# Order of the jobs of a group, distance of x gathers and stores, and place of the first searches in a sparse attention kernel

### What is the reference?

```python
h = jnp.maximum(_layernorm(x, axis=-1), 0.0)
q = h @ Wq.T + bq;  k = key @ Wk.T + bk;  v = value @ Wv.T + bv
scores = jnp.einsum('nd,md->nm', q, k) / q.shape[0] ** 0.5
s = scores * adj
s = jnp.where(jnp.abs(s) < 1e-05, -1000000000.0, s)
out = x + jnp.einsum('nm,md->nd', jax.nn.softmax(s, axis=-1), v) @ Wm.T + bm
```

### What does the change do?

The jobs of a group come in another order, by slots 4,5,2,16,3,7,6,3 in place of 4,7,16,6,5,3,3,2. The shares of VectorE in the weighted sums (`VECTOR_SLOTS`) go with it. There are eight x tiles in place of seven; the x rows of job j + 4 are gathered in step j (before: j + 3), and the gathers of job j + 2 stand ahead of the store of job j - 3 (before: behind it). The gathers of a job with 16 slots are split around the x gather. The searches of the first steps are distributed otherwise, in twos. The ranking of a group follows the search of its last tile by one step. The value chunks, whose sum TensorE makes at the start, are loaded and summed later. The order of small pieces within a step changes on each engine, and the dense path's test stands ahead of the wait for the last stores. The diff, cut to its core:

```diff
 CAPS = (16, 7, 6, 5, 4, 3, 3, 2)
-ORDER = (4, 1, 0, 2, 3, 5, 6, 7)
+ORDER = (4, 3, 7, 0, 5, 1, 2, 6)
...
 RING = 24
-X_RING = 7
+X_RING = 8
...
 FIRST = 11
 AHEAD = 14
+EARLY_SCANS = ((11,), (12, 13), (14, 15), (16,), (17, 18))
...
-VECTOR_SLOTS = (1, 2, 7, 2, 1, 1, 1, 1)
-LATE_VECTOR_SLOTS = (3, 6, 9, 5, 4, 2, 2, 1)
+VECTOR_SLOTS = (1, 1, 1, 7, 1, 2, 2, 1)
+LATE_VECTOR_SLOTS = (3, 4, 1, 9, 2, 6, 5, 2)
...
-        totals = product[1][:, 0:P]
+        totals = sb("totals", [P, P])
...
         def scans(j):
 
-            return range(FIRST, AHEAD) if j == 0 else range(AHEAD, AHEAD + 2) if j == 1 else range(j + AHEAD, j + AHEAD + 1)
+            return EARLY_SCANS[j] if j < len(EARLY_SCANS) else (j + AHEAD,)
...
         def dense_sync(sp):
             with if_dense(sp):
+                for b in range(X_RING):
+                    sp.wait_ge(out_stored[b], 16 * len(range(b, T, X_RING)))
...
         def rank_step_of(g):
 
-            return g * GROUP + GROUP - AHEAD
+            return next(j for j in range(T) if g * GROUP + GROUP - 1 in scans(j)) + 1
...
+            load_mask(8)
             load_values(0)
+            load_mask(9)
             load_values(1)
-            load_mask(8)
             load_values(2)
-            load_values(3)
-            load_mask(9)
-            load_values(4)
             load_mask(10)
             sp.wait_ge(recorded, 16 * GROUP)
             sp.dma_start(sorted_record[:, 0:GROUP, :], records[0:ROWS, :].rearrange("(i p) k -> p i k", p=P)).then_inc(first_sorted_in, 16)
+            load_values(3)
+            load_mask(11)
+            load_values(4)
             load_values(5)
-            load_mask(11)
+            load_mask(12)
             load_values(6)
-            load_mask(12)
             load_values(7)
             for t in range(13, T):
                 load_mask(t)
+            dense_sync(sp)
             for b in range(X_RING):
                 sp.wait_ge(out_stored[b], 16 * len(range(b, T, X_RING)))
-            dense_sync(sp)
...
-            def gather(j):
+            def gather(j, first=0, end=REST):
                 if j < T:
                     wait_for_sorted(jobs[j].group)
-                    for s in range(jobs[j].cap):
+                    for s in range(jobs[j].cap)[first:end]:
                         gather_slot(jobs[j], s)
...
+            gather_x(3)
             for j in range(T):
+                spread = j + 2 < T and jobs[j + 2].cap == REST
                 make_rstd(j + 1)
+                gather(j + 2, 0, TOP if spread else REST)
+                if spread:
+                    gather_x(j + 4)
+                    gather(j + 2, TOP, REST)
                 for g in range(1, GROUPS):
+                    if j == rank_step_of(g) + 1:
+                        scatter_records(g)
                     if j == rank_step_of(g) + 2:
                         load_sorted(g)
                 store_out(j - 3)
-                gather_x(j + 3)
-                for g in range(1, GROUPS):
-                    if j == rank_step_of(g) + 1:
-                        scatter_records(g)
-                gather(j + 2)
+                if j == rank_step_of(1) + 2:
+                    gather_x(j + 3)
+                if not spread and j != rank_step_of(1) + 1:
+                    gather_x(j + 4)
             store_out(T - 3)
             store_out(T - 2)
             store_out(T - 1)
+            dense_gpsimd(pool)
             for b in range(X_RING):
                 pool.wait_ge(out_stored[b], 16 * len(range(b, T, X_RING)))
-            dense_gpsimd(pool)
...
+            nc.scalar.activation(warm[:, :], half[:, :], ACT.Relu)
...
+            turn_h(1)
             count_nonzero(FIRST)
-            turn_h(1)
...
             for j in range(T):
-                early, last = jobs[j].cap == REST or j <= 1, scans(j)[-1]
+                first, *more = scans(j)
+                early = jobs[j].cap == REST or j <= 2
                 exponentials(j)
                 if not early:
-                    count_nonzero(last)
+                    count_nonzero(first)
                 if j == T - 1:
                     turn_ctx(j - 1)
                 diagonals(j)
+                if j == 0:
+                    make_h(2)
                 turn_h(j + 2)
-                if j == 0:
-                    make_words(FIRST + 1)
-                    count_nonzero(FIRST + 1)
-                    make_words(last)
-                if j == 1:
-                    count_nonzero(AHEAD)
-                    make_words(last)
-                if early:
-                    count_nonzero(last)
-                make_words(last + 1)
-                make_h(j + 3)
+                if early and j > 0:
+                    count_nonzero(first)
+                for t in more:
+                    make_words(t)
+                    count_nonzero(t)
+                make_words(scans(j + 1)[0])
                 if j < T - 1:
                     turn_ctx(j - 1)
+                make_h(j + 3)
             turn_ctx(T - 1)
             dense_scalar(act)
 
...
-            def score_slots(j):
+            def score_slots(j, first=0, end=REST):
                 job = jobs[j]
                 dve.wait_ge(q_made, 2 * j + 2)
-                for s in range(job.cap):
+                for s in range(job.cap)[first:end]:
...
+                spread, searches = jobs[j].cap == REST, j + AHEAD < T
+                ranks = [g for g in range(1, GROUPS) if j == rank_step_of(g)]
+                score_slots(j, 0, TOP)
+                if spread:
+                    for g in ranks:
+                        read_totals(g)
+                score_slots(j, TOP, REST)
                 mask_scores(j)
-                for g in range(1, GROUPS):
-                    if j == rank_step_of(g):
-                        read_totals(g)
-                early, searches = jobs[j].cap == REST or j <= 1, j + AHEAD < T
-                if early or not searches:
-                    if early:
-                        read_out(j - 2)
+                if spread:
+                    read_out(j - 2)
                     add_tail(j - 1)
                     make_weights(j)
-                    if not early:
-                        read_out(j - 2)
-                for t in scans(j)[:-1]:
+                elif j <= 2:
+                    make_weights(j)
+                elif not searches:
+                    add_tail(j - 1)
+                    make_weights(j)
+                    read_out(j - 2)
+                first, *more = scans(j)
+                search(first)
+                if j > 2 and searches and not spread:
+                    make_weights(j)
+                for g in ranks:
+                    if spread:
+                        make_place(g)
+                    else:
+                        read_totals(g)
+                decode(first)
+                for t in more:
                     search(t)
                     decode(t)
-                search(scans(j)[-1])
-                if not early and searches:
-                    make_weights(j)
-                for g in range(1, GROUPS):
-                    if j == rank_step_of(g):
-                        make_place(g)
-                decode(scans(j)[-1])
-                if j == 0:
-                    read_value_sum()
                 for g in range(1, GROUPS):
                     if j == rank_step_of(g) - 1:
                         classify(g)
-                if not early and searches:
+                if searches and not spread:
                     read_out(j - 2)
                     add_tail(j - 1)
+                if not spread:
+                    for g in ranks:
+                        make_place(g)
+                if j == 1:
+                    read_value_sum()
                 if j == T - 3:
                     judge_scans()
             judge()
+            add_tail(T - 1)
             read_out(T - 2)
-            add_tail(T - 1)
-            read_out(T - 1)
             dve.wait_ge(verdict_summed, 1)
             nc.vector.tensor_scalar(verdict_i[:, :], p_verdict, float(P), None, ALU.is_equal).then_inc(verdict_made, 1)
+            read_out(T - 1)
             dense_vector(dve)
...
-            for i in range(J // 2):
+            for i in range(3):
                 sum_values(i)
             pe.wait_ge(products_read, 2 * C + 4)
             turn_h(0)
             multiply_h(0)
             sum_shift(0)
             turn_h(1)
+            for i in range(3, 5):
+                sum_values(i)
             for j in range(T):
+                ranks = [g for g in range(1, GROUPS) if j == rank_step_of(g)]
+                for g in ranks:
+                    pe.wait_ge(q_made, 2 * j + 2)
+                    sum_totals(g)
                 multiply_h(j + 1)
                 if j == 2:
                     pe.wait_ge(products_read, 2 * C + 5)
                 multiply_ctx(j - 2)
                 for g in range(1, GROUPS):
```

(63 more changed lines are left out.)

### What did one profiled run look like?

The page is one execution under the profiler, slowest core; times in us unless marked ns, Lnnn a source line. Parts: engine busy times, 40 slices in busy tenths (PEclk is TensorE's granted clock), DMA queues, the critical chain, the costliest instruction groups (busy, mean ns, idle before and its releaser), DMA issues. The chain is left out here.

```text
span 598.4 us, 6210 instructions
## 1 busy us (share of the span) xinstructions
PE 471.1 (79%) x1446; PEld 237.1 (40%) x1462; DVE 450.2 (75%) x1538; ACT 382.8 (64%) x571; POOL 326.2 (55%) x357
## 2 busy tenths in 40 slices
PE   0096898796289898797898988998969992699970
PEld 0045444343045444343444434453525451355530
DVE  1999856577878997889589978897947567688720
ACT  4989888779739899996498999933325332243110
POOL 1000417565228856778388567786886775587110
PEclk9997799797779999999799999998979996799996
DMA  8999999998928899999488999666266773476000
GB/s 349 412 416 408 404 377 408 408 412 285 383 67 277 295 340 366 395 409 364 135 276 312 345 365 404 244 226 198 54 223 205 261 264 106 138 233 224 38 36 20
DMA packets 45383, 165.77 MB, mean 277 GB/s; under 512 B 13718, under 2 KB 14230, under 8 KB 41248
## 3 DMA queue, kind: packets, MB, share of 16 engines
q0 software_dynamic: 32784, 85.31, 40.7%
q1 hardware_dynamic: 12560, 80.03, 34.4%
HBM read 185.10 MB, written 8.67 MB: 324 GB/s over the span
## 5 line engine op out<-in xcount | busy, mean ns | idle before, releaser
L571 POOL DMA_INDIRECT ring<-in_kv,sorted_record x184 | 190.2, 1034 | 111.1 <-issue 49.3
L1085 PE MATMUL bank<-w_out,ctxT 128*128 128x512 f32 x256 | 123.9, 629 | 46.2 <-ACT ctxT L691 46.2
L1061 PE MATMUL bank<-w_scores,hT 128*128 128x512 f32 x256 | 117.6, 603 | 5.0 <-ACT hT L686 5.0
L846 DVE CUSTOM_DVE_ANT_0 product<-ring,q_t 128x512 f32<-128x512 f32 x184 | 116.8, 692 | 4.9 <-DMA ring<-in_kv,sorted_record 3.8
L657 ACT ACTIVATE words<-mask,one_bias 128x4096 uint8<-128x4096 f32 x28 | 103.8, 3706 | 11.2 <-DMA mask<-in_adj 11.2
L1098 PE MATMUL bank<-ring,diag 128*128 128x512 f32 x188 | 97.0, 657 | 14.5 <-ACT diag L712 14.3
L1085 PEld LDWEIGHTS bank<-w_out,ctxT 128*128 128x128 f32 x256 | 50.0, 201 | 116.1 <-issue 69.2
L666 ACT ACTIVATE mask<-mask 128x4096 uint8<-128x4096 uint32 x26 | 93.8, 3608 | 0.7
L609 POOL DMA_INDIRECT records<-record,place x32 | 34.0, 1062 | 71.0 <-DVE place L822 61.6
L1061 PEld LDWEIGHTS bank<-w_scores,hT 128*128 128x128 f32 x256 | 47.1, 194 | 53.3 <-issue 47.8
L599 POOL DMA_INDIRECT out<-x_t,sorted_record x32 | 37.2, 1164 | 54.4 <-DVE x_t L913 49.8
(11 more groups left out here) (132 smaller groups left out, 597.1 us busy)
## 6 DMA issues: line engine op xcount, KB each, us to landing
mask<-in_adj SPq DMA_DIRECT2D x28, 2048.0 KB, 10.3
ring<-in_adj SPq DMA_DIRECT2D x4, 2048.0 KB, 22.4
ring<-in_kv SPq DMA_DIRECT2D x8, 1024.0 KB, 14.5
ring<-in_kv,sorted_record POOLq DMA_INDIRECT x184, 6.3
ring<-in_wq SPq DMA_DIRECT2D x1, 1024.0 KB, 17.4
ring<-in_wk SPq DMA_DIRECT2D x1, 1024.0 KB, 23.1
ring<-in_wv SPq DMA_DIRECT2D x1, 1024.0 KB, 28.8
ring<-in_wmT SPq DMA_DIRECT2D x1, 1024.0 KB, 29.0
```

The lines of the kernel that those rows point to most:

```text
L571: nc.gpsimd.indirect_dma_start(out=ring[:, position, :], out_offset=None, in_=kv, in_offset=bass.IndirectOffsetOnAxis(ap=sorted_record[:, ...
L846: nc.vector.tensor_tensor_reduce(out=product[s % 2][:, :], in0=ring[:, job.at(s), 0:D], in1=q_t[:, :], scale=INV, scalar=0.0, op0=ALU.mult ...
L1061: nc.tensor.matmul(p_proj[j % 2][:, :], hT[:, c, :], w_scores[:, c, :], start=(c == 0), stop=(c == C - 1))
L1085: nc.tensor.matmul(p_out[:, :], ctxT[:, c, :], w_out[:, c, :], start=(c == 0), stop=False)
```

### What were the times without the change?

| what | value |
|---|---|
| median of 3 runs | 601.04 us (599.51 to 601.18) |
| the profiled execution | 600.08 us, span of its records 598.4 us |
| TensorE busy | 471.1 us (79%) |
| VectorE busy | 450.2 us (75%) |
| ScalarE busy | 382.8 us (64%) |
| GpSimd busy | 326.2 us (55%) |
| DMA, mean over the span | 277 GB/s |

### What did the forecast say?

The prediction took GpSimd's ring waits around the 16-slot job, leaving TensorE dry, as what stretches the groups; 10 + 8 + 8 + 2 = 28 us off 601 gave 573, set at 577, 8 times in 10 between 562 and 592.

### Faster or slower?

Run time went up by 1.1%.

The changed kernel takes 607.25 us (median; 604.15 to 609.86), the kernel before 600.62 on the same chip: a ratio of 1.0111, 95% interval 1.0056 to 1.0166. It is slower by about 1.1%.

A forecast was written before the change was run, and what follows sets the result against it.

The forecast's parts named there:

- The step that failed: GpSimd's ring-slot waits, 40.6 us in six, let TensorE run dry, 11.66 us in the first group, 10.67 in the last.
- the four stretches of its table: Time between 98 and 555 us, taken as four groups of about 114 us each, with no engine busy throughout.
- The slots were counted too small: Around the job of 16, three jobs in hand ask for 21 ring slots, 26 with the next, of 24.
- First group: First group of jobs: about 10 of TensorE's 11.66 us of idle time come back.
- Second group: Second group of jobs: 4 us expected back.
- Third: Third group of jobs: 4 us expected back, with TensorE busy for 101 and VectorE for 99 of 114 us.
- Last group: Last group of jobs: about 8 of TensorE's 10.67 us of idle time come back.
- End: After the last store issue at 585.05: 2 us shorter, the verdict being read before that store lands.
- The rival named in the prediction: Searches in twos and x gather awaiting sorted records: TensorE dry 3 us longer per group, 613 us; slower 0.10.

### Why was the prediction wrong?

The prediction was 577 us, and 607.25 were measured, 1.1% above the kernel before. The main cause of the slower time is the new order of the jobs. Put alone into the kernel before, it made that kernel 2.8% slower (617.35 us); the change with the old order put back took 598.64 us, 0.4% less than before by the medians and 0.9% by the ratio. The rest of the change, with the gathers ahead of the stores and the searches in twos, gains; the order loses more. In the changed kernel the larger part of that loss hangs on one place of the order: with only the job of 7 slots moved one place later it took 597.85 us.

**The step that failed: that the gathers' waits for free ring slots leave TensorE dry and stretch the groups.** The prediction took GpSimd's 40.6 us of such waits for the cause of TensorE's idle times of 11.66 us (first group) and 10.67 (last), and expected 26 us back in the groups. The trace of the kernel before contradicts it. TensorE goes on at 164.67 and at 505.52 us, in both cases when ScalarE has copied its input (`ctxT`), while GpSimd still waits for its ring slots, until 173.96 and 513.37. What held ScalarE stands between, in order of time:

```profile
157.71 3.71 ACT L657 ACTIVATE words<-mask,one_bias 128x4096 uint8<-128x4096 f32 x1 [3.08 <-DMA mask<-in_adj]
...
173.96 1.00 POOL L571 DMA_INDIRECT ring<-in_kv,sorted_record  x1 [20.35 <-DVE ctx_t L905]
...
502.35 0.63 ACT L673 ACTIVATE h_t<-x_t 128x512 f32<-128x512 f32 x1 [11.60 <-DMA x_t<-in_x,sorted_record]
...
513.37 0.99 POOL L571 DMA_INDIRECT ring<-in_kv,sorted_record  x1 [10.35 <-DVE ctx_t L905]
```

In the first group ScalarE waited for a mask, then packed it and made a norm before that copy. In the last it waited for an x gather, which did stand behind the 16 gathers of a job, as the prediction said, but these waited no more than 0.31 us each for anything: it was the issue of the gathers, some 1.3 us each, that took the time. The order alone confirms it: it left 0.3 of 42.8 us of ring waits, TensorE was still dry for 10.84 and 8.17 us in the same two groups, and GpSimd waited at the store instead, 82.1 us where it had waited 49.8. At these two places the ring wait was a symptom: an engine with slack waits wherever its next buffer comes from. The prediction also took the four stretches of its table for the groups, "about 114 us each"; the groups took 143.3, 118.7, 104.6 and 114.1 us, so that table could not show what stretches a group.

**The slots were counted too small.** The prediction counted 16 + 3 + 7 = 26 slots in hand. But GpSimd gathers the job of 7 while VectorE scores the job of 16, and VectorE adds the tail of the job of 2, and so frees its last slot, only after those 16 dot products: 2 + 16 + 3 + 7 = 28 of 24. So the change made new ring waits: 43.4 us after, 42.8 before. And these matter, for between such a wait and the `rstd` of the next job (the reciprocal standard deviation of its norm) GpSimd's program now has the scatters, the store and the x gather, which stood ahead of the gathers in the kernel before (there VectorE waited 2.53 us for the `rstd` behind the wait of 10.35). In the third group a wait of 9.62 us was followed by gathers, eight scatters, a store and an x gather, and VectorE then waited 3.76 us for the `rstd` of the next job and 5.58 for the one behind it. With only the job of 7 moved one place later in the first three groups (3,7,6 at their ends), the third group took 103.5 us instead of 112.5, and the kernel 597.85 instead of 607.25. That move changes all that hangs on the place, not the wait alone; the wait and the `rstd` behind it are what the traces show of it. The Trainium skill, "PSUM — Partial Sum Buffer", section "Engine vs sequencer instructions", says that the queue of GpSimd is strictly first in, first out; the trace agrees, with that `rstd` at 443.00 behind a gather held up until 422.94.

**What the order moved was not in the sum.** In the kernel before, the ranking of the next group fell on the job of 16 slots, whose dot products hid a part of its round trip from VectorE to TensorE and back. The new order puts a job of 2 slots there: VectorE's waits for the totals went from 10.5 to 30.8 us with the order alone. Moving the ranking off the job of 16 in the old order cost 5.1% (630.88 us), of which these waits are 16 us; the rest falls in steps for which the sorted records come a step later. The change itself moves TensorE's totals forward, and VectorE reads them then with no wait; it still waits 2.05 and 3.76 us for the ranks in two groups. How much of the order's 2.8% is the ranking stays open: with the ranking put back on the job of 16 the kernel took 614.17 us (2.0% above before), but that edit delays the sorted records as well. Open too is TensorE's clock: with the order alone its busy time rose by 9.9 us for the same work, at a mean granted clock of 0.898 in place of 0.928. In the change it rose by only 1.5 us (472.6 from 471.1).

**The terms one by one.** First group: 10 us less were foretold, and its jobs took 4.3 more, after a start that was 2.9 later. The doubled searches are a part of that: VectorE waits for ScalarE at the second one, and the tail stands behind both, so that TensorE was dry 12.91 and 13.54 us where it had been dry 11.66. The tail put between the two searches brought about 4 us back. Why the start is later was not tried; it is 105.6 us with the old order too, so it comes with the rest of the change. Second group: 4 foretold, 2.6 measured. Third: 4 less foretold, 7.8 more measured, in the group that the job of 7 holds up. Last group: 8 foretold, 6.3 measured, by luck: TensorE is still dry there for 8.24 us at the job of 16, and with the job of 7 moved in the other groups alone this group took 112.8 us in place of 107.8. End: 2 foretold, 2.1 measured, and the reason given, that the verdict is read before the last store lands, fits: the end is 11.1 to 12.8 us in every kernel with the changed program and 14.8 to 15.4 with the old one, whatever the order. The verdict's place alone was not tried.

The rival named in the prediction, the searches in twos and the x gather that waits for the sorted records (10.9 us after), pointed at real costs of the rest of the change, but that rest still gained.

"Perfetto Trace Analysis" of the Trainium skill, section "Optimization Strategy", advises to find the gaps of the engine that one works on and what blocks it. Here GpSimd, busy for 55%, had the most striking waits, and the kernel that had 42.5 us of the ring waits taken off was no faster; the two long gaps of TensorE, busy for 79%, ended on ScalarE.

### What carries over to other kernels?

When an engine with slack waits long for a buffer, ask first who would run sooner if it came free; if the idle time that it is blamed for ends before the wait does, as TensorE's did here, something else is the cause, and the wait only moves to the next instruction of that engine's program. Before reordering jobs of unequal size, list what else is tied to a place in the order (here the ranking of the next group) and which job's work hides it. A short operation on which the next job depends should not stand behind gathers that wait for buffers.

### What was not expected of the hardware?

In the steps of small jobs the number of slots did not set the time; that the chain from engine to engine sets it is the likely reading and was not tried. The last two jobs of the second group of the kernel before, of 3 and 2 slots, took 12.58 and 12.59 us, nearly as long as the job of 7 slots in the changed kernel (12.84). With no search left, steps of 9.66 to 9.67 us came up at different sizes: with jobs of 3 and 2 slots in the kernel before, with 4 and 5 in the same kernel with the new order.
